# Unread identity products on TensorE in the opening of the first attention layer

## What was changed

`pe_warm` multiplies the 128x128 identity with itself into the first 128 columns of bank 4, n times. Nothing reads the products: bank 4 is one of the two banks of the transposed scores, whose first use is at slot 22, and that use overwrites it. The products wait for nothing. 8 are issued ahead of the first transposes, 2 between the wait for the first weights and the projection q, 8 behind the projection k, and 2 behind each of the first 10 pairs of slots (slots 0 to 19): 38 in all.

```diff
+        def pe_warm(pe, bank, n):
+
+            for _ in range(n):
+                pe.matmul(bank[:, 0:P], ident[:], ident[:], start=True, stop=True, skip_group_check=True)
...
                 def pe_program(pe):
+                    pe_warm(pe, banks[4], 8)
                     pe_fill(pe, ("x", 0))
                     pe.wait_ge(w_loaded[0], 64)
+                    pe_warm(pe, banks[4], 2)
                     pe_fill(pe, ("q", 0))
                     pe_fill(pe, ("k", 0))
+                    pe_warm(pe, banks[4], 8)
                     pe.wait_ge(preset, PRESETS - 2)
 
                     for s0 in range(0, NSTEP, 2):
...
                             for use in fills_at(s):
                                 pe_fill(pe, use)
+                        if s0 + 2 < LAG:
+                            pe_warm(pe, banks[4], 2)
```

## What the kernel has to compute

```python
def _L0_attn_ref(x, w_qkv, scale, w_out, b_out):      # H = 16 heads of 8, N = 512 tokens
    qkv = x @ w_qkv
    q, k, v = heads(split(qkv))
    dots = einsum('bhnd,bhmd->bhnm', q, k) * scale
    allow = tril(ones((n, n)), k=-1)                  # strictly causal
    attn = masked_softmax(dots, allow)
    return (einsum('bhnm,bhmd->bhnd', attn, v)) @ w_out + b_out

x = x + _L0_attn_ref(layernorm(x), ...)
x = x + _L0_ffn_ref(layernorm(x), ...)    # 16 experts, top 4
x = x + _L1_attn_ref(layernorm(x), ...)
x = x + _L1_ffn_ref(layernorm(x), ...)    # 8 experts, top 1
```

## Baseline

| | before |
|---|---|
| median of 3 executions | 1043.94 us (1041.40 to 1045.41) |
| profiled execution, its own time | 1048.45 us |
| span of the profiled execution | 1046.7 us |
| mean granted TensorE clock over the span | 0.921 of full |
| TensorE matmul busy over the span | 907.9 us (87%) |
| VectorE busy | 733.8 us (70%) |
| ScalarE busy | 645.3 us (62%) |
| GpSimd busy | 531.1 us (51%) |

### One profiled run, no edit

How to read it: one execution, slowest core, us unless ns; L and a number is a source line. 1 busy time by engine, 2 the same in 40 slices (tenths; PEclk the granted TensorE clock), 3 DMA queues, 4 the chain that set the end, 5 groups by cost and what they waited for, 6 DMA issues and landing times. The chain is left out here.

```text
span 1046.7 us, 19121 instructions
## 1 busy us (share of the span) xinstructions
PE 907.9 (87%) x6022; PEld 596.6 (57%) x6022; DVE 733.8 (70%) x2088; ACT 645.3 (62%) x1435; POOL 531.1 (51%) x655
## 2 busy tenths in 40 slices
PE   5999888897789999977999899989999987963396
PEld 2444444443567888864556576656665754552296
DVE  5577777762667999986889778877896889444022
ACT  2465565543767888863766677777776766741165
POOL 4143626343023344300565867687678767951444
PEclk8699999965899999998999999999999989985599
DMA  5000000000184544500000000000000000001882
GB/s 173 1 2 1 2 3 21 2 22 1 42 237 107 132 110 114 125 2 1 2 2 1 2 1 2 2 1 2 2 1 2 1 2 1 2 1 51 285 281 88
DMA packets 31514, 47.72 MB, mean 46 GB/s; under 512 B 3804, under 2 KB 18673, under 8 KB 31424
## 3 DMA queue, kind: packets, MB, share of 16 engines
q1 hardware_dynamic: 29488, 43.42, 14.7%
q0 software_dynamic: 1504, 3.17, 0.8%
q10 hardware_dynamic: 432, 0.01, 0.0%
HBM read 40.25 MB, written 6.79 MB: 45 GB/s over the span
## 5 line engine op out<-in xcount | busy, mean ns | idle before, releaser
L1446 POOL TENSOR_SCALAR probs<-probs,rinv 128x128 f32<-128x128 f32 (+3 forms) x256 | 273.7, 1084 | 110.0 <-DVE rinv L1314 110.0
L1308 DVE CUSTOM_DVE_ANT_0 probs<-psum,adj 128x128 f32<-128x128 f32 (+3 forms) x256 | 122.2, 478 | 58.9 <-PE psum L1173 43.1
L1381 ACT ACTIVATE probs<-probs,rowmin 128x128 f32<-128x128 f32 (+3 forms) x256 | 141.6, 559 | 28.7 <-DVE rowmin L1308 27.5
L1390 ACT ACTIVATE pt<-psum 128x128 f32<-128x128 f32 (+3 forms) x256 | 98.3, 435 | 75.2 <-PE psum L1183 73.1
L796 ACT ACTIVATE pT<-psum 128x1024 f32<-128x1024 f32 (+3 forms) x128 | 89.8, 701 | 72.4 <-PE psum L588 71.3
L1173 PE MATMUL psum<-k_sb,q_sb 64*128 64x256 f32 (+3 forms) x512 | 111.1, 487 | 21.6 <-DVE rowmin L1308 21.0
L726 DVE TENSOR_REDUCE top<-psum 128x2 f32<-128x256 f32 (+3 forms) x128 | 102.8, 818 | 27.4 <-PE psum L576 27.1
L1297 DVE MAX8 top<-w 128x8 f32<-128x131 f32 (+3 forms) x208 | 103.2, 496 | 4.6
L1704 ACT ACTIVATE m_hid<-psum,b1t 128x512 f32<-128x512 f32 x128 | 84.2, 688 | 33.9 <-PE psum L1560 32.2
L1647 DVE TENSOR_TENSOR m_hid<-m_hid,r_share 128x1024 f32<-128x1024 f32 x64 | 85.6, 1337 | 24.7 <-ACT m_hid L1704 18.6
L1183 PEld LDWEIGHTS psum<-ident,probs 128*128 128x128 f32 x640 | 68.3, 141 | 58.2 <-POOL probs L1446 32.5
(11 more groups left out here) (281 smaller groups left out, 1854.2 us busy)
## 6 DMA issues: line engine op xcount, KB each, us to landing
r_share<-shares SPq DMA_DIRECT2D x14, 1024.0 KB, 7.3
s_wb<-in_w_all SPq DMA_DIRECT2D x23, 514.5 KB
sorted_x<-blank SPq DMA_DIRECT2D x1, 2967.0 KB, 19.1
s_xg<-sorted_x SPq DMA_DIRECT2D x23, 129.0 KB, 3.0
r_w1s<-in_w SPq DMA_DIRECT2D x16, 128.0 KB, 6.1
r_w2s<-in_w SPq DMA_DIRECT2D x16, 128.0 KB, 6.9
r_share<-shares SPq DMA_DIRECT2D x8, 256.0 KB, 3.4
x_tok<-in_x SPq DMA_DIRECT2D x4, 256.0 KB, 3.9
```

What stands on the lines that cost most here:

```text
L1308: dve.tensor_tensor_reduce(probs[:, k, 0:K], s_bank[h][:, 0:K], adj[:, OFF[i]:OFF[i] + K], 1.0, FLOOR, ALU.add, ALU.min, rowmin[:, k:k + 1 ...
L1381: act.activation(probs[:, k, 0:K], probs[:, k, 0:K], ACT.Exp, bias=rowmin[:, k:k + 1], scale=-1.0, accum_out=rsum[:, k:k + 1]).then_inc(ex ...
L1390: act.activation(pt[:, (2 * n + h) % 4, 0:K], t_bank[h][:, 0:K], ACT.Copy).then_inc(pt_ready, 1)
L1446: pool.tensor_scalar(probs[:, k, 0:K], probs[:, k, 0:K], rinv[:, k:k + 1], None, ALU.mult).then_inc(normed, 1)
```

## Measured

New time over old: 0.996, so close to no change.

| | before | changed |
|---|---|---|
| median of 20 executions each | 1044.95 us (1037.72 to 1048.47) | 1039.90 us (1033.21 to 1050.92) |
| ratio to before, 95% interval | | 0.996 (0.9942 to 0.9979) |
| span of the profiled execution | 1046.7 us | 1031.1 us |
| mean granted clock over that span | 0.921 | 0.944 |

The change makes the kernel faster by 0.4%, about 4 us (2.2 to 6.1 by the interval). The ratio is taken over the fast executions alone and is not the quotient of the two medians (0.9952).

The account below looks back on a forecast made before the run. TensorE was taken to set the pace throughout, at the low clock in the opening. A 6.4 us gain there, less half a microsecond for a dip, was to carry to the end: 1038 us, 8 times in 10 between 1033.5 and 1044.

Parts of the forecast that it names:

- the likeliest of the three outcomes: Whole kernel: faster by over 0.5%, given 0.54, against 0.34 for within 0.5% and 0.12 for slower.
- The sum of the opening: Up to the third unit: first slot about 1 us sooner, first unit 10.3 instead of 11.4, second 13 instead of 17.3; 6.4 us.
- the half microsecond kept back: At slot 20, where the products end: half a microsecond taken off the gain for the chance that the clock dips.
- the start from which the gain was counted: Opening before the change: units start at 15.76, 27.17 and 44.5 us, so the first two take 11.4 and 17.3 us.
- The products between the slots: First two units: sixteen products (4.2 us) in the first, four in the second, about 0.26 us each at full clock.
- The other side of the forecast: First unit: clock falls anyway, twenty products cost 0.52 us each, 10.4 us less little idle time; about 1051 us; slower given 0.12.

## Looking back

### Why the prediction was right, and where its size came from

The time before was 1044.95 us, the time after 1039.90 us, a ratio of 0.996 (0.9942 to 0.9979). The forecast was 1038 us, with 1033.5 to 1044 as its range, on the ground that identity products ahead of the first slot and between the first slots would keep TensorE at its full clock through the first two units of the attention (a unit is 16 slots, issued in pairs). The time lies in the range, but the gain came out smaller, about 4 us by the ratio against 5.9 forecast, and the likeliest of the three outcomes, faster by over 0.5% (0.54), did not come about: 0.4% belongs to the one given 0.34.

**The main cause is that clock, and the 18 products ahead of the first slot bring it.** In the trace of before the granted clock was 0.50 from 17.2 to 44.5 us; in that of the changed kernel it was full from 8.1 to 124 us. With the 18 products ahead alone the kernel took 1040.92 us, 0.995 of before (0.9914 to 0.9986), and its third unit started at 38.27 us instead of 44.5; with the 20 between the slots alone it took 1047.70 us, 1.0049 of before.

**The sum of the opening was right, its parts less so.** It gave 6.4 us at the third unit's start; the two traces show 44.5 and 37.8 us, 6.7 us. The first slot came 2.0 us sooner where 1 was forecast: 0.35 us lie ahead of the projection q, as the first transposes, too, ran at full clock, and 1.7 us between its start and the first slot, with the projections q and k. Those two, before and then in the changed kernel:

```profile
10.37 2.04 PE L519 MATMUL psum<-xb,wq 128*128 128x512 f32 x2 [0.78 <-ACT xb L759]
12.21 1.80 PE L522 MATMUL psum<-xb,wk 128*128 128x512 f32 x2
```

```profile
10.02 1.10 PE L524 MATMUL psum<-xb,wq 128*128 128x512 f32 x2
10.96 1.02 PE L527 MATMUL psum<-xb,wk 128*128 128x512 f32 x2
```

The first unit took 10.7 us (10.3 forecast), the second 13.4 (13); that the sum came within 0.3 us is in part luck, as 1 us too little at the first slot stands against 0.4 us too much in each unit. A product cost 0.27 us at full clock (0.26 forecast). No dip behind the last products was seen in five traces of kernels with all 38; the half microsecond kept back for it was for nothing.

**The step that was mis-sized: the start from which the gain was counted.** One trace of before, with a second unit of 17.3 us and its third unit at 44.5 us, was taken for the typical opening. How long the clock stays low there differs from execution to execution: the kernel before showed 42.68 us in a second trace, 42.95 us in a variant altered only in the attention's tail, and, started 2.23 us later, 41.86 us with that delay taken off, a mean of 43.0 with the first; the second unit took 15.6, 15.8 and 14.8 us in these three. Five traces with all 38 products lie between 37.82 and 38.32 us (in two of them less the delay of a later start), a mean of 38.1. So the gain at the third unit is 4.9 us in the mean and not 6.7, and 4.9 is inside the interval of the measured ratio (2.2 to 6.1 us). The Trainium skill, on its page "TensorE: Matmul & The Clock Gate" (Part 1, What's actually happening), calls the number of products that run at the low clock at a kernel's start "run-variable". The first rise of the clock here agrees with it: it came at 13.8 and 14.3 us in the two traces of the kernel before, and at 26 us with the products between the slots alone, behind the same instructions up to the first slot. What moved the third unit of the kernel before is a later stretch at the low clock, 27.3 us in its first trace, 17.1 and 3.4 us in its second.

**The products between the slots were priced on the wrong picture of the first unit.** The forecast had TensorE set the pace there. At full clock with the products ahead alone TensorE was busy 6.65 of the unit's 8.99 us, and VectorE, whose maxima open the next slots, ended its longest wait (1.55 us). The 16 products filled that spare time and more: the unit took 10.71 us with them. In the second unit they paid back the same, 13.39 us against 15.19, because without them the clock fell for 10.2 us. In sum they brought next to nothing: 24.10 us from the first slot to the third unit with them, 24.18 without, and times that cannot be told apart (0.996 and 0.995 of before).

**The other side of the forecast** was that the clock falls all the same and the products between the slots cost at the low clock, for 1051 us. It did not come about, but the kernel with those products alone shows that the cost was real: in its trace the clock was low up to 26 us, its first unit took 15.1 us instead of 11.4, and it ended 0.5% slower, at 1047.70 us.

**That the first profiles differ by 15.6 us** is the change only in part; the rest are the two executions that they show. 6.7 us lie ahead of the third unit, 4.5 us in the attention's tail (from the last penalty of the first block of rows to the first hidden activation of the experts, 48.2 us before, 43.7 after) and 3.2 us in the last stage (from the first hidden activation of the second experts to the end, 58.9 us before, 55.7 after). The tail's part is not in every execution of the changed kernel: started 2.23 us later, it took 48.2 us for the tail with the clock at 0.50 from 222 to 266 us. The last stage took 55.5 us in the second trace of the unaltered kernel before. Over the executions, the time at the low clock, worked out as (1 - mean granted clock) x 2 x span (the time ahead of the first recorded rise isn't in it), was 147 us on average in 93 of the kernel before and 137 us in 31 of the changed one; the first trace of before had 165 us and the first of the changed kernel 115.5, the lowest of the 31. The opening alone would make it 21 us less (27.3, 20.5, 20.5 and 17.1 us in the four traces with the opening of before), so elsewhere the changed kernel spent about 11 us more at the low clock, an estimate; what that cost is not shown.

What stays open is whether the change makes the short tail more frequent: of the changed kernel's four traces without products in the tail, started on time or later, three show 43.6 to 44.8 us and one 48.2, while three of the kernel before all show 48.2. Open, too, is which of the 18 products ahead are needed, the 8 before the transposes, the 2 before the projection q or the 8 behind k: they were only left out together.

### What to carry to other kernels

Where a trace shows the low clock behind an idle stretch at the start of a long product phase, try unread products in that idle stretch first: here they cost next to nothing, and alone they gave all of the gain (0.995 of before, 0.996 with the others). Products between the working slots had to be paid for. Count the gain of a clock change from several traces: a single one can show the longest or the shortest low stretch. And judge it by the ratio of many executions, since a pair of profiles may differ by three times the real gain.

### What the runs showed of the hardware

TensorE stayed at the low clock while it was nearly always busy: in the second unit of before it was busy for 16.73 of 17.30 us at 0.50 throughout:

```profile
27.17:44.47 17.30, 16.73 (x67) 7.87 (x67) 8.27 (x11) 7.10 (x8) 1.71 (x4) 0.50 0.00 0
```

With products in the attention's tail alone the clock was low there for 30.7 us instead of 44.4, and the tail was longer, 53.5 us instead of 48.2. With the opening's products as well the clock was low for only 6.8 us there, and the tail took 44.2 us, no less than the 43.6 to 44.8 us of three traces of the changed kernel without them. In this tail a higher clock bought with products on TensorE was no gain in itself.

A microsecond at the low clock went with far less than half a microsecond of time. In the opening of the kernel before, 6.8 us less at the low clock (20.5 instead of 27.3) brought the third unit 1.8 us forward, 0.26 us for each. Fitted over the executions, the span grows by 0.15 us for each (93 of the kernel before, correlation 0.79) and by 0.27 us (31 of the changed one, 0.87). The Trainium skill's page "TensorE: Matmul & The Clock Gate" (Terms) puts the penalty at the throttled time x (1 - K/N), which is half a microsecond at the lower level; in this kernel, where other engines set the pace of much of that time, the measurement decides.
